# Mixture of experts followed by a stencil: order of the expert slots, y loads behind a counted wait, stencil buffers over dead memory

## The chip, the core and the metric

The kernel runs on one core of one Trainium2 chip. The metric is the device time of one execution in microseconds (us); lower is better. The core has five engines with a queue each: TensorE (PE in the rows; PEld is its weight load), VectorE (DVE), ScalarE (ACT), GpSimd (POOL) and SyncE (SP), which here only issues transfers.

## What is computed

A layer norm, a per-channel normalisation with a style, a top-2 mixture of 8 experts, and then one step of a stencil on the result, which is 8 images of 256 x 256. There are 2048 tokens of 256 channels, and an expert is 256 to 1024 to 256.

```python
probs = softmax(h_flat @ router_w)
gates, idx = top_k(probs, 2); gates = gates / gates.sum(-1)
hid  = relu(h_flat @ exp_w1[e] + exp_b1[e])
eout = hid @ exp_w2[e] + exp_b2[e]
f    = x + sum over the two experts of gate * eout
...
Af, Bf = A_grid * f, B_grid * f
df   = -(grad(Af[0], 1) + grad(Af[1], 2)) + 0.5 * (grad2(Bf[0], 1) + grad2(Bf[1], 2) + 2 mixed terms)
out  = maximum(f + df * dt, 0)
```

Each token goes to the two experts that it chose, so 4096 rows are multiplied. How many go to which expert depends on the inputs; the program is built for any numbers.

## The kernel before, in words

**Front.** About 55 us: norms, style, router, top-2. VectorE counts the rows of each expert and sorts them into columns of 128 rows. An expert with c rows takes `(c + 127) >> 8` pairs of columns and one single column if bit 7 of `c + 127` is set. Pairs are laid from column 0 up, singles from column 38 down; 39 columns are there, and those between the two ends are left empty. `t_end` holds the running sums of pairs and singles over the experts.

**Expert slots.** The columns are worked off in 23 slots of a fixed order, 16 of two columns (pairs) and 7 of one (singles). Before, every third slot is a single (`s % 3 == 2`), slot 2 holds column 32 and slot 22 holds columns 30 and 31. For each slot SP loads the expert's two weights (`load_w1`, `load_w2`), ScalarE and VectorE split weights and rows into a high and a low part (`split_*` on ScalarE, `low_*` on VectorE), GpSimd gathers the rows (`gather`), TensorE turns them (`turn`), multiplies (`layer1`, `layer2`), VectorE adds the bias (`finish`) and GpSimd scatters the result into `y_rows` in DRAM (`scatter`). A row of an empty place has a target outside of `y_rows` and is skipped.

The order is written out by hand for each engine, in order. TensorE's step k is `layer1(k + 1)`, `turn(k + 2)`, `layer2(k)`; VectorE's step k is `source(k + 2)`, `finish(k - 2)`, `low_w1(k + 1)`, the low parts of slot k, `low_w2(k)`. Slots 0 to 3 are straight code, 4 to 21 a loop of six slots taken three times, 22 straight code again.

**Stencil.** Four pairs of images g = 0 to 3. SP loads the two scattered rows of each token (`y_first` for g = 0 in four parts, `y_in` for the rest). For g = 0 VectorE adds them up (`add_up`, semaphore `t_f`); for g = 1 GpSimd (`plus`); for g = 2, 3 accumulating transfers that GpSimd issues (`add_y1`, `add_y2`), after ScalarE has multiplied them with the gates (`gated`). ScalarE scales the field into PSUM (`FD`), VectorE makes the products (`products`), GpSimd the centre (`center`, `merge`), TensorE sums over rows into PSUM (`own_rows`, `all_rows`, `added`, `next_rows`), ScalarE applies the final maximum and SP stores. Between the two parts stand these waits of SP:

```python
sp.wait_ge(l2_done, NS)
for par in range(2):
    sp.wait_ge(y_out[par], 16 * cols_of_parity(NS - 1 - par))
```

`y_out` counts the landed scatters of the even and the odd slots, so no y row is read before the last scatter has landed. The table of coefficients (`gr`, `edge_w`; semaphore `grids_ok`) is made by VectorE in one piece of code after the loop.

Of the kernel before, what the change touches and what calls it, by code (L numbers as in the profile page):

```python
# [7 lines left out]
ALU = mybir.AluOpType  # L8
# [50 lines left out]

LAST_BANKS = (0, 4)  # L60
# [77 lines left out]
def moe_then_stencil(nc, x, ids, dt, exp_w1, exp_b1, exp_w2, exp_b2, a_grid, b_grid, small, consts, out):  # L138
# [4 lines left out]
    with ctx:  # L143
# [27 lines left out]
        sent = sb("sent", [P, 1])  # L171

# [111 lines left out]
        with ExitStack() as phase:  # L284
            def own(name, shape, dt_=F32):
# [3 lines left out]
            Y1, Y2 = ([own(f"{n}_{g}", [P, 4 * D])[:, :] for g in range(NB // 2)] for n in ("t_y1", "t_y2"))  # L289
            F0, FV = ([own(f"{n}_0", [P, 4 * D])[:, :]] for n in ("t_f0", "t_f"))  # L290
            GG, GF, PA, PB, CC, U1, U2, PP, OUT = (
                [own(f"{n}_{par}", [P, 4 * D])[:, :] for par in range(2)]
                for n in ("t_keep", "t_kept", "t_a0f", "t_b2f", "t_d1b2f", "t_u1", "t_b0f", "t_pf", "t_out"))
# [52 lines left out]
        l2_half, y_half = sem("l2_half"), sem("y_half")  # L346
# [32 lines left out]
        def field(g):  # L379
            return FV[0] if g == 0 else x_sb[:, 4 * g:4 * g + 4, :].rearrange("p j d -> p (j d)")  # L380

        TURNS = 6
        FIRST, ROUNDS = 4, 3
        assert NS == FIRST + TURNS * ROUNDS + 1
# [11 lines left out]
        def single(k, m):  # L396
            return k // 3 if m is None else TURNS // 3 * m + k // 3 - TURNS // 3
# [18 lines left out]
        def _(sp):  # L416
# [59 lines left out]
            for k in range(NS - 2, NS):  # L476
# [44 lines left out]
            sp.wait_ge(hrows_out, 16 * (NJ + 1))  # L521


        @block.scalar
        def _(act):
# [131 lines left out]
            def step(k, m, last_slot=False):  # L657
                s, par = at_slot(k, m), k % 2
                e = act.value_load(e_idx[0:1, bass.DynSlice(s, 1)], min_val=0, max_val=E - 1)
# [19 lines left out]
                if k > 0:  # L679
# [9 lines left out]
            with act.Fori(1, ROUNDS + 1) as m:  # L689
                for k in range(FIRST, FIRST + TURNS):  # L690
                    step(k, m)
            step(NS - 1, None, last_slot=True)
# [9 lines left out]

            act.wait_ge(grids_ok, 1)
            act.wait_ge(l2_done, NS)
            act.wait_ge(y_ok, NS)
# [20 lines left out]
            keep(0)  # L726
            for g in range(NPAIR):
# [840 lines left out]
```

## Time and profile before

| what | value |
|---|---|
| time, median of 3 runs | 357.83 us (357.82 to 358.08) |
| span of the profiled execution (first to last instruction) | 356.3 us; its own time is not given beside it |
| busy: TensorE, VectorE, ScalarE, GpSimd | 304.0, 285.2, 252.6, 160.7 us |
| chain that ended last, by engine | TensorE 72%, VectorE 13%, DMA 6%, ScalarE 3% |
| chain, costliest lines | L1005 24%, L1032 19%, L1034 10% (the two layers of the experts) |
| TensorE's granted clock over the span | 0.951 of full speed |

How to read it: the chain of waits is followed back from the last instruction, at each step to what released it. For most of the time it lies on TensorE, in the slots; after the slots it goes through a scatter, the y loads, ScalarE, VectorE, GpSimd and accumulating transfers. The shares are averages over stages with different limits, so what counts here are the rows around the hand-over from the slots to the stencil, near 300 us.

### The profile page before, as it was taken

What the parts mean: (1) busy time and instruction counts of PE and PEld (TensorE: products, weight loads), DVE (VectorE), ACT (ScalarE), POOL (GpSimd) and SP (SyncE); (2) the same over time, 40 slices, a digit from 0 to 9 for tenths busy, and PEclk for the clock granted to TensorE, in tenths of its full rate; (3) what the DMA queues carried; (4) which work ended last, traced back from release to release, by engine and by line L of the source; (5) the groups of instructions that cost most, each with busy time, mean ns of one, the idle gap of its engine ahead of it and who ended that gap; (6) DMA issues with size and microseconds to landing.
All of it is one profiled execution on the core that took longest, in us unless ns stands there. A gap on an engine that the chain in (4) does not pass through costs nothing.

```text
span 356.3 us, 6562 instructions
## 1 busy us (share of the span) xinstructions
PE 304.0 (85%) x1963; PEld 264.1 (74%) x1963; DVE 285.2 (80%) x523; ACT 252.6 (71%) x465; POOL 160.7 (45%) x136
## 2 busy tenths in 40 slices
PE   1759133899999999999999999999999988467886
PEld 0648123899999999999999999999999978122334
DVE  4896773598899889988888988998898893299991
ACT  1688213796997899699699979969978870188421
POOL 2566306144345445543533554554354413287650
PEclk9999655899999999999999999999999999699999
DMA  7904355886677787766867886776784500596832
GB/s 270 379 7 127 110 225 168 312 265 218 213 256 264 269 278 254 263 198 244 281 205 261 266 294 208 247 242 224 229 266 152 158 3 30 171 300 118 179 103 77
DMA packets 49860, 74.27 MB, mean 208 GB/s; under 512 B 3349, under 2 KB 40751, under 8 KB 49712
## 3 DMA queue, kind: packets, MB, share of 16 engines
q1 hardware_dynamic: 45104, 62.29, 53.5%
q0 software_dynamic: 4368, 11.54, 10.6%
q10 hardware_dynamic: 368, 0.20, 0.2%
q8 instruction: 9, 0.15, 0.2%
q14 instruction: 11, 0.09, 0.1%
HBM read 63.51 MB, written 9.31 MB: 204 GB/s over the span
## 4 chain that ended last, share of the span: by engine, by line
PE 72%; DVE 13%; DMA 6%; ACT 3%; issue 3%; POOL 1%; SPq 1%; DVEq 0%; POOLq 0%; ACTq 0%
PE psum L1005 24%; PE psum L1032 19%; PE psum L1034 10%; PE psum L998 5%; PE psum L974 2%; PE psum L1000 2%; PE psum L1027 2%; DMA t_y<-y_rows 2%; PE psum L1069 1%; DMA x_sb<-t_y 1%; PE psum L913 1%; PE psum L924 1%; DMA x_sb<-in_x_dram 1%; PE psum L1068 1%; DVE t_d1b2f L1540 1%
## 5 line engine op out<-in xcount | busy, mean ns | idle before, releaser
L798 POOL DMA_INDIRECT gathered<-h_rows,src_cur x40 | 64.9, 1622 | 123.1 <-DVE src_cur L1336 103.3
L1032 PE MATMUL psum<-w_split,hid 128*128 128x512 f32 x296 | 106.7, 403 | 1.4 <-DVE y_sb L1388 1.4
L1005 PE MATMUL psum<-slot_h,w_split 128*128 128x256 f32 x768 | 97.4, 287 | 2.3 <-DVE slot_h L1353 1.5
L1005 PEld LDWEIGHTS psum<-slot_h,w_split 128*128 128x128 f32 x768 | 95.4, 195 | 3.5 <-issue 2.9
L1034 PE MATMUL psum<-w_split,hid 128*128 128x256 f32 x296 | 82.8, 280 | 0.0
L1347 DVE TENSOR_TENSOR w_split<-raw_b,w_split 128x2048 fp32r<-128x2048 f32 x23 | 52.7, 2292 | 19.6 <-ACT w_split L622 19.6
L1032 PEld LDWEIGHTS psum<-w_split,hid 128*128 128x128 f32 x296 | 55.6, 188 | 14.1 <-issue 1.7
L654 ACT ACTIVATE hid<-relu 128x512 fp32r<-128x512 f32 (+1 forms) x92 | 51.0, 590 | 16.4 <-DVE relu L1359 16.4
L811 POOL DMA_INDIRECT y_rows<-y_sb,dst_cur x39 | 48.7, 1249 | 28.6 <-issue 11.6
L645 ACT ACTIVATE relu<-psum,b_cur 128x256 f32<-128x256 f32 x128 | 53.6, 490 | 10.8 <-PE psum L1005 9.0
L1341 DVE TENSOR_TENSOR w_split<-raw_a,w_split 128x2048 fp32r<-128x2048 f32 x23 | 52.6, 2285 | 8.8 <-DMA gathered<-h_rows,src_cur 5.9
L1034 PEld LDWEIGHTS psum<-w_split,hid 128*128 128x128 f32 x296 | 55.9, 189 | 0.0
L615 ACT ACTIVATE w_split<-raw_a 128x2048 fp32r<-128x2048 f32 x23 | 44.8, 1946 | 12.2 <-DMA raw_a<-in_L_cond_exp_w_dram 12.2
L622 ACT ACTIVATE w_split<-raw_b 128x2048 fp32r<-128x2048 f32 x23 | 44.8, 1946 | 0.0
L1370 DVE TENSOR_TENSOR hid<-relu,hid 128x512 fp32r<-128x512 f32 x64 | 41.1, 683 | 0.4 <-ACT hid L654 0.3
L998 PE MATMUL psum<-slot_h,w_split 128*128 128x256 f32 x112 | 26.3, 331 | 0.0
L1000 PE MATMUL psum<-slot_h,w_split 128*128 128x128 f32 x112 | 24.9, 223 | 0.0
L642 ACT ACTIVATE relu<-psum,b_cur 128x128 f32<-128x128 f32 x56 | 17.4, 364 | 6.1 <-PE psum L1000 6.1
L1000 PEld LDWEIGHTS psum<-slot_h,w_split 128*128 128x128 f32 x112 | 21.4, 191 | 0.0
L998 PEld LDWEIGHTS psum<-slot_h,w_split 128*128 128x128 f32 x112 | 21.1, 188 | 0.3
L913 PE MATMUL psum<-cst,z 128*128 128x128 f32 x32 | 8.6, 429 | 12.6 <-DVE z L1159 12.6
L974 PE MATMUL psum<-cst,gathered 128*128 128x128 f32 x80 | 13.3, 282 | 6.1 <-DMA gathered<-h_rows,src_cur 6.1
(184 smaller groups left out, 395.3 us busy)
## 6 DMA issues: line engine op xcount, KB each, us to landing
raw_a<-in_L_cond_exp_w_dram SPq DMA_DIRECT2D x23, 1024.0 KB, 6.2
raw_b<-in_L_cond_exp_w_dram SPq DMA_DIRECT2D x23, 1024.0 KB, 5.6
t_y<-y_rows SPq DMA_DIRECT2D x6, 512.0 KB, 8.4
x_sb<-in_x_dram SPq DMA_DIRECT2D x4, 512.0 KB, 6.7
h_rows<-h_tok SPq DMA_DIRECT2D x16, 128.0 KB, 2.2
x_sb<-t_y POOLq DMA_DIRECT2D x4, 512.0 KB, 4.8
out_dram<-t_out SPq DMA_DIRECT2D x3, 512.0 KB, 3.0
b_all<-in_L_cond_exp_b_dram SPq DMA_DIRECT2D x1, 1024.0 KB, 10.4
```

Of the source, the lines that this page charges most:

```text
L615: act.activation(w_split[:, 0, par, 0, :], w1_raw[par], ACT.Copy).then_inc(w1_hi, 1)
L645: last = act.activation(relu[:, bank, i, :], banks[bank][:, ST * i:ST * i + ST], ACT.Relu, bias=bias)
L654: act.activation(hid[:, par, 0, 2 * bank:2 * bank + 2, 0:n], relu[:, bank, :, 0:n], ACT.Relu if width(k) == 1 else ACT.Copy).then_inc(hid_ ...
L798: pool.indirect_dma_start(out=gathered[:, par, t, :], out_offset=None, in_=h_rows, in_offset=bass.IndirectOffsetOnAxis(ap=src_cur[:, par, ...
L811: pool.indirect_dma_start(out=y_rows, out_offset=bass.IndirectOffsetOnAxis(ap=dst_cur[:, par, t:t + 1], axis=0), in_=y_sb[:, par, t, :], i ...
L998: pe.matmul(both, w_split[:, 0, par, 0, at:at + P], slot_h[:, par, :, k, 0:P], start=(k == 0), stop=False)
L1000: last = pe.matmul(both[:, 0, :], w_split[:, 0, par, 1, at:at + P], slot_h[:, par, 0, k, 0:P], start=False, stop=(k == KD - 1))
L1005: last = pe.matmul(banks[bank][:, ST * (blk % 2):ST * (blk % 2) + rows], w_split[:, 0, par, w, at:at + P], slot_h[:, par, h, k, 0:rows], s ...
L1032: pe.matmul(out.rearrange("p (w d) -> p w d", w=2), hid[:, par, 0, blk, P * t:P * t + P], w_split[:, 1, par, :, D * blk:D * blk + D], star ...
L1034: last = pe.matmul(out[:, 0:D], hid[:, par, 1, blk, P * t:P * t + P], w_split[:, 1, par, 0, D * blk:D * blk + D], start=False, stop=(blk = ...
L1341: dve.tensor_tensor(w_split[:, 0, par, 1, :], w1_raw[par], w_split[:, 0, par, 0, :].bitcast(F32), ALU.subtract).then_inc(w1_lo, 1)
L1347: dve.tensor_tensor(w_split[:, 1, par, 1, :], w2_raw[par], w_split[:, 1, par, 0, :].bitcast(F32), ALU.subtract).then_inc(w2_lo, 1)
```

## The change

It has five parts. (1) The slot order: singles at slots 2, 5, 8, 11, 14, 17 and 22, taken from column 38 down, so that slot 22 is column 32 and slot 21 is columns 30 and 31. (2) SP's wait ahead of the y loads: instead of `l2_done` and all scatters it waits for layer 1 of slot 21, the weight splits of slot 22, and a number of landed scatters per parity (`due_i`) that VectorE derives from `t_end`. A pair slot 21 counts only if there are 16 pairs or 8 singles, slot 22 only if there are 7 singles. (3) Slots 21 and 22 end in another way: layer 2 in the form with three products into half a bank (`late_layer2`), ScalarE copies out (`raw_out`), GpSimd adds the bias and scatters (`late_scatter`) ahead of its stencil work. (4) The stencil's buffers lie over memory that is dead early: y of g = 0, 1 over the raw layer-1 weights, y of g = 2, 3 and the first set of work buffers over the layer-1 splits and the raw layer-2 weights. `add_up` works in place in `x_sb`. (5) The loop runs twice instead of three times and slots 16 to 22 are straight code; the coefficient table (`grids`) is made ahead of VectorE's step 19 instead of after the loop; steps for a slot 23 that does not exist are left out.

```diff
+SINGLE_AT = (2, 5, 8, 11, 14, 17, 22)
+LATE = 21
 def width(s):
-    return 1 if s % 3 == 2 else TB
+    return 1 if s in SINGLE_AT else TB
 def first_col(s):
-    return ROWS + s // 3 if s % 3 == 2 else 2 * (2 * (s // 3) + s % 3)
+    before = sum(n < s for n in SINGLE_AT)
+    return NC - 1 - before if s in SINGLE_AT else TB * (s - before)
 def out_bank(s):
-    return (5, 6, 5)[s % 3]
+    return {21: 6, 22: 5}.get(s, (5, 6, 5)[s % 3])
...
-        FIRST, ROUNDS = 4, 3
+        FIRST, ROUNDS = 4, 2
+        LOOPED = FIRST + TURNS * ROUNDS
...
-            sp.wait_ge(l2_done, NS)
-            for par in range(2):
-                sp.wait_ge(y_out[par], 16 * cols_of_parity(NS - 1 - par))
+            sp.wait_ge(w1_hi, NS)
+            sp.wait_ge(w1_lo, NS)
+            sp.wait_ge(l1_done, BANKS * (LATE + 1))
+            sp.wait_ge(due_ok, 1)
+            due = []
+            for n in range(2):
+                before = 16 * cols_of_parity(LATE + n - 2)
+                due.append(sp.value_load(due_i[0:1, n:n + 1], min_val=before,
+                                         max_val=before + 16 * width(LATE + n)))
+            for n, par in enumerate((LATE % 2, 1 - LATE % 2)):
+                sp.wait_ge(y_out[par], due[n])
...
+            def raw_out(s):
+                par, w, bank = s % 2, width(s), out_bank(s)
+                act.wait_ge(l2_done, s + 1)
+                act.wait_ge(y_out[par], 16 * cols_of_parity(s - 2))
+                act.activation(y_sb[:, par, 0:w, :], psum[:, bank:bank + w, 0:D], ACT.Copy).then_inc(y_raw, 1)
...
             keep(0)
+            raw_out(LATE)
+            raw_out(LATE + 1)
+            act.wait_ge(y_raw, 2)
...
+            def late_scatter(s):
+                par, w, at = s % 2, width(s), first_col(s)
+                e = pool.value_load(e_idx[0:1, s:s + 1], min_val=0, max_val=E - 1)
+                pool.wait_ge(y_raw, s - LATE + 1)
+                pool.tensor_tensor(y_sb[:, par, 0:w, :], y_sb[:, par, 0:w, :],
+                                   b2_all[:, bass.DynSlice(e, 1), :].broadcast_to([P, w, D]),
+                                   ALU.add).then_inc(y_late, 1)
+                pool.wait_ge(y_late, s - LATE + 1)
+                for t in range(w):
+                    pool.indirect_dma_start(
+                        out=y_rows, out_offset=bass.IndirectOffsetOnAxis(ap=dst_i[:, at + t:at + t + 1], axis=0),
...
-            scatter(NS - 1, None, halves=True)
+            pool.wait_ge(l1_done, BANKS * NS)
+            for par in range(2):
+                pool.memset(NEXT[par][:, :], 0.0).then_inc(next_clear, 1)
+            late_scatter(LATE)
+            late_scatter(LATE + 1)
...
+            for k in range(LOOPED, LATE):
+                step(k, None)
+            layer1(LATE + 1, None)
+            late_layer2(LATE)
+            late_layer2(LATE + 1)
             pe.wait_ge(grid_in, 64)
-            pe.wait_ge(y_first[0][0], 16)
...
+            pairs_used, singles_used = t_end[0:1, 0, E - 1:E], t_end[0:1, 1, E - 1:E]
+            dve.tensor_scalar(used_f[:, 0:1], pairs_used, PAIRS - 0.5, 32.0, ALU.is_ge, ALU.mult)
+            dve.tensor_scalar(used_f[:, 1:2], singles_used, SINGLES + 0.5, 32.0, ALU.is_ge, ALU.mult)
+            link(dve.tensor_scalar(used_f[:, 2:3], singles_used, SINGLES - 0.5, 16.0, ALU.is_ge, ALU.mult))
...
+            dve.tensor_tensor(due_i[:, 0:1], due_f[:, :], used_f[:, 1:2], ALU.add).then_inc(due_ok, 1)
...
+                if k == NS - 1:
+                    low_w2(k, m)
+                elif k > 0:
                     low_w1(k + 1, m)
...
+            for k in range(LOOPED, NS):
+                if k == LATE - 2:
+                    grids()
+                dve_step(k, None)
+            dve.wait_ge(l1_done, BANKS * NS)
...
             for g in range(NPAIR):
+                if g == 1:
+                    dve.wait_ge(l2_done, NS)
                 products(g)
```

VectorE, around the end of the coefficient table (`gr` is its last product; `dst_cur`, `y_sb` belong to `finish`). Before:

```order
L1458 TENSOR_TENSOR edge_w<-edge_w,edge_t 128x16
L1459 COPY edge_w<-edge_w 128x2x16
L1460 TENSOR_SCALAR gr<-grid 128x512
L1461 TENSOR_SCALAR gr<-gr 128x1024
L1376 TENSOR_LOAD e_idx
L1376 ISA x2
L1380 COPY dst_cur<-dst_i 128x1
L1384 ISA
L1384 TENSOR_TENSOR y_sb<-psum,b_all 128x256
L1388 TENSOR_TENSOR y_sb<-y_sb,psum 128x256
```

and now:

```order
L1527 TENSOR_TENSOR edge_w<-edge_w,edge_t 128x16
L1528 COPY edge_w<-edge_w 128x2x16
L1529 TENSOR_SCALAR gr<-grid 128x512
L1530 TENSOR_SCALAR gr<-gr 128x1024
L1412 COPY src_cur<-src_i 128x2
L1452 TENSOR_LOAD e_idx
L1452 ISA x2
L1456 COPY dst_cur<-dst_i 128x1
L1460 ISA
L1460 TENSOR_TENSOR y_sb<-psum,b_all 128x256
L1464 TENSOR_TENSOR y_sb<-y_sb,psum 128x256
```

The table moved from behind the loop, ahead of the finish of slot 20, to ahead of step 19, where the finish of slot 17 (one column: `128x256`) stands behind it, and after that all of the low parts of slot 19.

GpSimd, from the last scatters to the stencil (with what each waits for). Before:

```order
L811 DMA y_rows<-y_sb,dst_cur 4096x256 [waits y_ok,dst_ok] x2
L811 DMA y_rows<-y_sb,dst_cur 4096x256
L811 DMA y_rows<-y_sb,dst_cur 4096x256 [waits y_half,dst_ok]
L811 DMA y_rows<-y_sb,dst_cur 4096x256 [waits y_ok]
L867 MEMSET t_next 128x512 x2
L859 TENSOR_TENSOR t_kept<-t_keep,t_f 128x1024 [waits t_keep,t_f]
L836 TENSOR_TENSOR x_sb<-x_sb,t_y_1 128x1024 [waits t_gated]
```

and now (the last two rows are the start of the second late scatter, whose add and single DMA follow, and then the same `t_kept` and `x_sb` rows):

```order
L849 DMA y_rows<-y_sb,dst_cur 4096x256 [waits y_ok,dst_ok]
L849 DMA y_rows<-y_sb,dst_cur 4096x256
L887 MEMSET t_next 128x512 [waits l1_done]
L887 MEMSET t_next 128x512
L857 TENSOR_LOAD e_idx
L857 ISA x2
L859 ISA [waits y_raw]
L859 TENSOR_TENSOR y_sb<-y_sb,b_all 128x512
L864 DMA y_rows<-y_sb,dst_i 4096x256 [waits y_late]
L864 DMA y_rows<-y_sb,dst_i 4096x256
L857 TENSOR_LOAD e_idx
L857 ISA x2
```

Ahead of the first stencil product (`t_kept`) there now stand two bias adds, two register loads and three DMA issues that wait for ScalarE's copies (`y_raw`).

SP, ahead of the y loads (`t_y`). Before:

```order
L448 ISA x2
L451 ISA [waits w2_lo,w2_hi]
L451 DMA raw_b<-in_L_cond_exp_w_dram 128x8x256
L487 DMA t_y_0<-y_rows 128x2x256 [waits y_out1,y_out0,l2_done]
L487 DMA t_y_0<-y_rows 128x2x256 x3
L491 DMA t_y_1<-y_rows 128x4x256 x2
```

and now:

```order
L468 ISA [waits w2_lo,w2_hi]
L468 DMA raw_b<-in_L_cond_exp_w_dram 128x8x256
L506 TENSOR_LOAD due_i [waits l1_done,due_ok,w1_lo,w1_hi]
L506 ISA x2
L506 TENSOR_LOAD due_i
L506 ISA x2
L512 DMA t_y_0<-y_rows 128x2x256 [waits y_out0,y_out1]
L512 DMA t_y_0<-y_rows 128x2x256 x3
L516 DMA t_y_1<-y_rows 128x4x256 x2
L516 DMA t_y_2<-y_rows 128x4x256 x2
```

The wait for `l2_done` is gone; the loads wait for `y_out` alone, against numbers that two register loads fetch beforehand.

## Rows read from the trace of the kernel before

**Rows 1.** Windows: us, then busy us of PE, PEld, DVE, ACT, POOL; clock, DMA share, GB/s.

```profile
273.60:301.70 28.10, 26.57 (x199) 25.11 (x198) 21.54 (x39) 16.62 (x29) 8.13 (x7) 1.00 0.22 61
301.70:313.00 11.30, 5.23 (x8) 2.15 (x8) 3.83 (x9) 2.21 (x3) 2.16 (x4) 0.70 0.59 171
```

**Rows 2.** Timeline of TensorE around the last slots: start us, us, line, count, [idle before].

```profile
290.09 0.47 PE L1032 MATMUL psum<-w_split,hid 128*128 128x512 f32 x1 [1.45 <-DVE y_sb L1388]
...
295.71 5.90 PE L1027 MATMUL psum<-w_split,hid 128*128 128x256 f32 x48
```

**Rows 3.** Chain that ended last, from the last scatter on: start us, us, what.

```profile
302.86 2.10 DMA y_rows<-y_sb,dst_cur
...
305.01 0.38 SPq L487
...
306.45 5.65 DMA t_y<-y_rows
...
313.11 0.70 ACT psum L739
...
325.56 4.61 DMA x_sb<-t_y
```

**Rows 4.** DMA queue in the window 302.8 to 305 us: packets, MB, share.

```profile
q0 software_dynamic: 48, 0.00, 1.4%
```

**Rows 5.** Timeline of TensorE, slots 18 to 20.

```profile
252.16 5.92 PE L1005 MATMUL psum<-slot_h,w_split 128*128 128x256 f32 x48
257.93 0.38 PE L974 MATMUL psum<-cst,gathered 128*128 128x128 f32 x2
...
263.79 0.28 PE L998 MATMUL psum<-slot_h,w_split 128*128 128x256 f32 x1
```

**Rows 6.** Chain in an earlier round: the layer 1 of a single, then a turn of four.

```profile
82.10 0.12 PE psum L998
...
85.75 0.45 PE psum L974 x4
```

**Rows 7.** Timeline of VectorE: two finishes, a weight split, the coefficient table's start and end.

```profile
256.10 0.42 DVE L1388 TENSOR_TENSOR y_sb<-y_sb,psum 128x256 f32<-128x256 f32 x1
...
264.49 0.16 DVE L1336 COPY src_cur<-src_i 128x2 int32 x1
...
265.35 0.69 DVE L1388 TENSOR_TENSOR y_sb<-y_sb,psum 128x512 f32<-128x512 f32 x1
...
276.96 2.28 DVE L1341 TENSOR_TENSOR w_split<-raw_a,w_split 128x2048 fp32r<-128x2048 f32 x1
...
285.92 0.17 DVE L1448 TENSOR_SCALAR dt_n<-dt_b 128x8 f32<-128x8 f32 x1
...
289.01 0.14 DVE L1380 COPY dst_cur<-dst_i 128x1 int32<-128x1 int32 x1
```

**Rows 8.** Timeline of GpSimd: a scatter beside a weight split, a late scatter, the first stencil product.

```profile
277.92 2.20 POOL L811 DMA_INDIRECT y_rows<-y_sb,dst_cur  x1 [0.44 <-issue]
...
299.61 0.98 POOL L811 DMA_INDIRECT y_rows<-y_sb,dst_cur  x1 [0.30 <-DVE y_sb L1394]
...
313.16 2.36 POOL L859 TENSOR_TENSOR t_kept<-t_keep,t_f 128x1024 f32<-128x1024 f32 x1 [8.32 <-DVE t_f L1484]
```

**Rows 9.** DMA issues in the window 298 to 300.6 us: count, us to landing.

```profile
y_rows<-y_sb,dst_cur POOLq DMA_INDIRECT x2, 2.4
```

**Rows 10.** Timeline from 315 us: GpSimd's two adds, four TensorE rows, an accumulating transfer.

```profile
315.50 4.88 POOL L836 TENSOR_TENSOR x_sb<-x_sb,t_y 128x1024 f32<-128x1024 f32 x2
...
317.87 1.88 PE L1069 MATMUL psum<-t_b0f,cst 128*128 128x512 f32 x4
...
320.34 0.99 POOL L840 DMA_DIRECT2D x_sb<-t_y  x1
```

**Rows 11.** Timeline of VectorE at the start of the products of g = 2.

```profile
331.59 1.22 DVE L1523 TENSOR_TENSOR psum<-gr,psum 128x1016 f32<-128x1016 f32 x1 [0.17 <-ACT psum L739]
```

**Rows 12.** Timeline of VectorE ahead of the first slot.

```profile
55.88 2.29 DVE L1341 TENSOR_TENSOR w_split<-raw_a,w_split 128x2048 fp32r<-128x2048 f32 x1 [2.75 <-POOL sent L820]
```

More of the change, by code:

```diff
@@ L475, in _ @@
                     load_w2(k, m)
-            for k in range(NS - 2, NS):
+            for k in range(LOOPED - 1, NS):
                 if k < NS - 1:
@@ L678, in step @@
                 high(k, m, 3)
-                if k > 0:
+                if k > 0 and not last_slot:
                     split_w2(k, m)
@@ L691, in _ @@
                     step(k, m)
+            for k in range(LOOPED, NS - 1):
+                step(k, None)
             step(NS - 1, None, last_slot=True)
@@ L827, in _ @@
                     scatter(k - 2, m)
-            scatter(NS - 3, None)
-            scatter(NS - 2, None)
-            scatter(NS - 1, None, halves=True)
+            for k in range(LOOPED, NS):
+                if k + 2 < NS:
+                    gather(k + 2, None)
+                scatter(k - 2, None)
+            pool.wait_ge(l1_done, BANKS * NS)
+            for par in range(2):
+                pool.memset(NEXT[par][:, :], 0.0).then_inc(next_clear, 1)
+            late_scatter(LATE)
+            late_scatter(LATE + 1)
             def plus(g, c):
@@ L864, in merge @@
                 pool.tensor_tensor(PP[g % 2], PP[g % 2], GF[g % 2], ALU.add).then_inc(t_s_pool, 1)
-            for par in range(2):
-                pool.memset(NEXT[par][:, :], 0.0).then_inc(next_clear, 1)
             center(0)
@@ L1021, in layer2 @@
                 for t in range(width(k)):
[L1022 to L1023 removed]
+                    out = banks[out_bank(k) + t]
                     for blk in range(FB):
[L1025 to L1031 removed]
                         pe.matmul(out.rearrange("p (w d) -> p w d", w=2), hid[:, par, 0, blk, P * t:P * t + P],
@@ L1036, in layer2, with late_layer2 @@
                                          start=False, stop=(blk == FB - 1))
-                    if halves and t == 0:
-                        last.then_inc(l2_half, 1)
+                last.then_inc(l2_done, 1)
+            def late_layer2(s):
+                par = s % 2
+                pe.wait_ge(w2_hi, s + 1)
+                pe.wait_ge(w2_lo, s + 1)
+                pe.wait_ge(hid_lo, BANKS * (s + 1))
+                pe.wait_ge(y_ok, LATE)
+                for t in range(width(s)):
+                    out, n = banks[out_bank(s) + t][:, 0:D], 0
+                    for blk in range(FB):
+                        for h, w in PARTS:
+                            last = pe.matmul(out, hid[:, par, h, blk, P * t:P * t + P],
+                                             w_split[:, 1, par, w, D * blk:D * blk + D],
+                                             start=(n == 0), stop=(n == 3 * FB - 1))
+                            n += 1
                 last.then_inc(l2_done, 1)
@@ L1042, in step @@
                 layer1(k + 1, m)
-                turn(k + 2, m)
+                if m is not None or k + 2 < NS:
+                    turn(k + 2, m)
                 layer2(k, m)
@@ L1389, in right @@
                                              psum[:, out_bank(k) + t0:out_bank(k) + t1, D:2 * D], ALU.add)
-                if halves:
-                    for t, (done, out) in enumerate(((l2_half, y_half), (l2_done, y_ok))):
-                        dve.wait_ge(done, 1 if t == 0 else s + 1)
-                        dve.tensor_tensor(y_sb[:, par, t:t + 1, :],
-                                          banks[LAST_BANKS[t]][:, 0:D].rearrange("p (t d) -> p t d", t=1),
-                                          bias, ALU.add).then_inc(out, 1)
-                    return
                 dve.wait_ge(l2_done, s + 1)
```

123 lines of the change are left out of this document (63 added, 60 removed).

## The prediction, made before the changed kernel was run

> **What bounds the kernel now.** I read the chain of waits first, then the windows by stage, then the timelines of the engines around 300 us. In the slots TensorE bounds: from 273.60 to 301.70 us it is busy for 26.57 of 28.10 us [rows 1], and the one gap in it is 1.45 us ahead of layer 2 of slot 21, where it waits for a finish of VectorE that stands behind the coefficient table [rows 2]. Layer 2 of slot 22 ends at 295.71 + 5.90 = 301.61. From there the chain leaves TensorE: the last scatter is issued at 302.86 and lands 2.10 us later, at 304.96; the first y load goes out at 305.01; the last of the four first parts lands at 306.45 + 5.65 = 312.10; ScalarE scales the second half of the field at 313.11 [rows 3]. So 11.5 us pass between the last multiply and the stencil's start, and TensorE does only 5.23 us of work in that window, at a granted clock of 0.70 [rows 1]. That hand-over is what the change shortens. Behind 313.11 VectorE's products, GpSimd's adds and the accumulating transfers alternate in the chain until 356.3; the change leaves their work as it is.
>
> **Does the counted wait let go early?** Counting the reference's top-2 choices for these inputs gives 797, 619, 522, 517, 472, 607, 224 and 338 rows for the eight experts: 3+2+2+2+2+2+1+1 = 15 pairs and 6 singles. Pair 15 (columns 30, 31) and the seventh single (column 32) are empty, so no extra count is due for slots 21 and 22. The trace bears out half of it: the last scatter before, of column 31, moved 48 packets with 0.00 MB [rows 4]. So the loads wait for the scatter of slot 20.
>
> **When does that scatter land?** Slots up to 17 keep their kinds and places, so I start from TensorE's row at 257.93, the end of layer 1 of slot 19. The steps, from rows: a turn of four 0.45 and layer 1 of a single 85.75 - 82.10 = 3.65 [rows 6]; layer 1 of a pair 257.93 - 252.16 = 5.77; a turn of two 0.22 (taken as half of the four); layer 2 of a pair 263.79 - 258.15 = 5.64 [rows 5]; the late form of layer 2 5.90 for 48 rows, so 2.95 for 24 [rows 2].
> Slot 20 is now a pair, so its turn ends at 258.38. Layer 2 of slot 18 then waits for the finish of slot 17, which ended at 256.10 + 0.42 and now has the table ahead of it: 289.01 - 285.92 = 3.09 us [rows 7], so 259.61. That is a stall of 1.23, in place of the 1.45 removed. Then: layer 2 of 18 to 265.25, layer 1 of 20 to 271.02, turn 271.47, layer 2 of 19 to 277.11, layer 1 of 21 to 282.88, turn 283.10, layer 2 of 20 to 288.74, layer 1 of 22 to 292.39, late layer 2 of 21 to 298.29, of 22 to 301.24. VectorE is late by up to 3 us in step 19, but four pairs in a row give it back: its step 20 began 264.49 - 257.93 = 6.56 us after the end of a pair's layer 1, and that layer 1 alone with its layer 2 takes TensorE 11.4.
> TensorE's end is thus nearly the old one; the gain is in what no longer waits for it. VectorE's step 21 ends at 282.88 + 6.56 = 289.44. The finish takes 265.35 + 0.69 - 264.49 = 1.55 [rows 7], so y of slot 20 is ready at 290.99. GpSimd issues its two scatters then, but at that moment VectorE begins the weight split of slot 22, 2.28 us. An issue beside such a split took 2.20 us and ended 0.88 after it (277.92 + 2.20 against 276.96 + 2.28), another 0.98 [rows 7, 8]. So the first issue ends at 293.27 + 0.88 = 294.15, the second begins 0.30 later, and 2.4 us after its start it has landed [rows 9]: 296.85. The first y load goes out at 296.90 instead of 305.01, **8.11 us earlier**.
> The Trainium skill (GPSIMD Engine Reference, Specifications) says that GpSimd's SBUF interfaces are shared with VectorE and contended by VectorE instructions with two SBUF inputs; the weight split has two, and the 2.20 against 0.98 agrees. If the issue were not held, the loads would go out 2.2 us sooner, and the sum would be 349.3 instead of 349.7, since GpSimd would bind then (below).
>
> **What else must be there by then?** All y loads move by the same 8.11, so the field is added up in time for ScalarE at 305.00. The others that meet there: TensorE's opening rows for the first pair, 1.88 for four such rows at full clock [rows 10], end at 301.24 + 1.88 = 303.12. ScalarE's two copies out end near 301.8 (about 0.6 each, by its 0.70 for a 128 x 512 copy [rows 3]) and the first half of the field near 302.5. GpSimd, late scatter of 21: from 298.9, an add of 512 elements at half of 4.88 / 2 [rows 10], so 1.22, then two issues of 0.98 with gaps of 0.30, to 302.7; of 22: 0.61, a gap and an issue, to about 304.6. Its first stencil product began at 313.16 [rows 8], which moves to 305.05. So it has about 0.45 us to spare.
> The rest keeps its distances. GpSimd's lead matters there: its two adds end at 315.50 + 4.88, the first accumulating transfer goes out at 320.34 [rows 10], the second at 325.56 and lands 4.61 later [rows 3], and VectorE has only 0.17 us of idle ahead of the products of g = 2 [rows 11], so GpSimd and VectorE are level in that stage.
> **What I cost at nothing.** VectorE's six operations for the counts: ahead of its first weight split it stands still for 2.75 us [rows 12], and six small operations with three waits fit, at most some 1.2 us; without that cover they would be paid in full. SP's two register loads: SP is free from 282.88, 14 us before the loads are due. The loop's third round as straight code issues the same instructions, and the moved buffers and the in-place adds issue as many as before. The dropped slot 23 lay inside the old stall. The two clears that GpSimd now does ahead of the late scatters fall between 295.4 and 298.9, where it waits for ScalarE.
>
> **Sum.** 356.3 - 8.1 = 348.2 us of span. The median of the runs lies 357.83 - 356.3 = 1.53 above that span, which I keep: **349.7 us**. Less than 0.2% (0.7 us) could not be told from no change. The bounds of the three uncertain terms: the stall of the table is 0 (if layer 2 of 18 finds its finish done) to the whole 3.09; I take 1.23, as the rows give it. The hold of the first issue is 0 to 1.2 and its knock-on; I take the whole, since the nearest row is the same pair of instructions. GpSimd's three late issues and register loads take nothing more than 0.98 each, or up to 2.20 each if VectorE's adds hold them too, 3.7 in all; I take nothing, since the VectorE operation beside the held issue is one of 2048 elements, and these are of 256.
>
> **Rivals.** *GpSimd becomes the bound.* While it issues the late scatters, VectorE adds up the field in eight operations that read y and x from SBUF. If each of the three issues is stretched as in [rows 8], GpSimd reaches its first stencil product up to 3.7 - 0.45 = 3.2 us late, and the accumulating transfers pass it on: up to 352.9, about 351.3 if half of it is met. For it: the row of 2.20. Against: the adds come one by one as loads land and are short. The rule of the Trainium skill (GPSIMD Engine Reference, Specifications) speaks for this rival, since these adds have two SBUF inputs as well. *No stall at the table.* If layer 2 of slot 18 does not wait, TensorE, the scatter and the late scatters all move by 1.23: 348.5, and somewhat less if the first issue is also not held. For it: VectorE is busy for 21.54 of 28.10 us in that window [rows 1], so it has room. Against: the finish that it delays is waited for at once. *The wait does not let go (slower).* If slot 21 or 22 held rows, from 16 pairs or 7 singles on, the loads would wait for the last late scatter: issue at about 303.6, landing 2.1 later, first load at 305.75, 0.74 later than now: 358.6. The counts, one short on both sides, and the empty scatter speak against it; a wrong count would do the same. A slot 22 whose split parts come late, so that TensorE ends late, would cost what it is late, less about 2.
>
> **How the numbers follow.** Forecast 0.50 (349.0 to 350.4); GpSimd bound 0.22 (350.4 to 352.9); no stall 0.20 (347.8 to 349.0); slot 22 late 0.05 (351 to 353); the wait does not let go 0.03. The range goes to 347.7 below, and to 352.6 above, which leaves out the last tenths of the GpSimd case, the late slot's end and the slower case. Faster is all but the last, with a little left for a loss that I have not seen: 0.96; the slower case 0.03; level 0.01.
>
> **What would show it.** In the profile after: a stall of about 1.2 us on TensorE at layer 2 of slot 18 behind VectorE's finish; late layer 2 ending near 301.2; the first y load near 296.9, ahead of that end; a scatter issue of slot 20 near 3 us beside the weight split; the first stencil product of GpSimd near 305.0 and ScalarE's second half near 305.0; idle of VectorE ahead of later products still some tenths. It is wrong if the y loads go out after 300 us, if TensorE ends beyond 303, or if GpSimd's first product comes over 1 us after the field is there.

## The result, and the profile after

The changed kernel takes **353.73 us** (median of four runs, 352.53 to 354.00) against 357.82 us (357.70 to 358.08) before: a ratio of 0.9875, 95% interval 0.9857 to 0.9893. It is faster by 4.1 us; the forecast was 8.1 us (349.7 us), and the measured time lies above the stated range, which ended at 352.6. Measured again beside the experiments, the same kernel had a ratio of 0.9846 (0.9814 to 0.9877), 352.64 against 357.85 us. So about half to two thirds of the forecast gain came.

The profiled execution took 353.71 us with a span of 351.9 us (before: 356.3). SP's timeline has this row for the first y loads (start us, us, queue, line, operation, count):

```profile
297.71 1.91 SPq L512 DMA_DIRECT2D t_y<-y_rows  x4
```

and the view of TensorE's waits between 238 and 300 us this one (for what: us in total, times, longest):

```profile
PE psum L1081 <- DVE y_sb L1464: 1.2, 1, 1.2
```

They go out at 297.71 instead of 305.01 [rows 3], ahead of the end of TensorE's late layer 2 at about 302.0, and the stall at layer 2 of slot 18 is there with 1.2 us. So the wait does let go early and the table costs what the forecast says. Part of the gain is lost behind that. The chain that ended last, from the late layer 2 on (start us, us, engine or transfer, what it makes, line):

```profile
293.36 5.82 PE psum L1099 x48
299.20 0.61 ACT y_sb L739
299.99 1.30 POOL y_sb L859
...
303.38 1.22 POOL y_rows L864
304.62 0.99 POOL y_sb L859
...
306.37 0.99 POOL y_rows L864
307.37 2.38 POOL t_kept L918
309.75 2.33 POOL x_sb L895
312.12 0.43 issue
312.55 3.35 POOL x_sb L895
315.90 4.69 DMA x_sb<-t_y
...
321.14 4.62 DMA x_sb<-t_y
```

Before, the chain went from the last scatter over the y loads to ScalarE's second half of the field [rows 3]. Now it doesn't touch the loads: from ScalarE's copy of slot 21 (L739) it goes through GpSimd alone, from the bias add for slot 21 (L859) over its scatters (L864) to the first stencil product (L918), the two field sums of g = 1 (L895) and the first accumulating transfer. GpSimd's timeline shows the same with what it waited for (in brackets: idle before, and who ended it):

```profile
299.99 1.29 POOL L859 TENSOR_TENSOR y_sb<-y_sb,b_all 128x512 f32<-128x512 f32 x1 [2.79 <-ACT y_sb L739]
302.07 1.00 POOL L864 DMA_INDIRECT y_rows<-y_sb,dst_i  x1 [0.79 <-POOL y_sb L859]
303.38 1.22 POOL L864 DMA_INDIRECT y_rows<-y_sb,dst_i  x1 [0.30 <-issue]
304.62 0.98 POOL L859 TENSOR_TENSOR y_sb<-y_sb,b_all 128x256 f32<-128x256 f32 x1
306.37 0.99 POOL L864 DMA_INDIRECT y_rows<-y_sb,dst_i  x1 [0.78 <-POOL y_sb L859]
307.37 2.38 POOL L918 TENSOR_TENSOR t_kept<-t_keep,x_sb 128x1024 f32<-128x1024 f32 x1
309.68 2.38 POOL L895 TENSOR_TENSOR x_sb<-x_sb,t_y 128x1024 f32<-128x1024 f32 x1
312.55 3.40 POOL L895 TENSOR_TENSOR x_sb<-x_sb,t_y 128x1024 f32<-128x1024 f32 x1 [0.48 <-POOL x_sb L895]
315.90 0.98 POOL L899 DMA_DIRECT2D x_sb<-t_y  x1
```

Two brackets matter: 0.79 and 0.78 us between a bias add and the first scatter that waits for it. And the two field sums of g = 1 took 4.88 us together before [rows 10]; now they fill 309.68 to 315.95, with a hole of 0.48 us and a second sum of 3.40. VectorE's side of it, with the eight field sums (L1554) first:

```profile
300.51 1.46 DVE L1554 SCALAR_TENSOR_TENSOR x_sb<-t_y,gates,x_sb 128x256 f32<-128x256 f32 x2 [2.97 <-DMA t_y<-y_rows]
302.87 3.41 DVE L1554 SCALAR_TENSOR_TENSOR x_sb<-t_y,gates,x_sb 128x256 f32<-128x256 f32 x6 [0.91 <-DMA t_y<-y_rows]
...
312.53 1.21 DVE L1610 TENSOR_TENSOR t_d1b2f<-t_b2f 128x1016 f32<-128x1016 f32 x1
313.78 3.25 DVE L1612 TENSOR_TENSOR t_u<-t_d1b2f,t_a0f 128x1024 f32<-128x1024 f32 x1
```

The field is complete at 302.87 + 3.41 = 306.28, so GpSimd, free at 307.37, comes 1.09 us late for it. The first accumulating transfer goes out at 315.90 instead of 320.34 [rows 10]: 4.44 us sooner, and the span is 4.4 us shorter. What GpSimd gains there is the whole gain.

### The profile page after: what moved, and what is told of

The parts are those of the page before. It is cut to its first block, busy times and chain, and to the rows that moved or that the text cites. A ratio compares the mean times of both kernels' runs of the same rounds, so it can differ in the third digit from the quotient of the medians.

```text
span 351.9 us, 6424 instructions
## 1 busy us (share of the span) xinstructions
PE 304.7 (87%) x1969; PEld 264.9 (75%) x1969; DVE 287.5 (82%) x522; ACT 253.9 (72%) x467; POOL 165.0 (47%) x137
## 4 chain that ended last, share of the span: by engine, by line
PE 72%; DVE 9%; DMA 5%; ACT 5%; POOL 4%; issue 3%; SPq 0%; POOLq 0%; DVEq 0%; ACTq 0%
PE psum L1062 25%; PE psum L1081 19%; PE psum L1083 10%; PE psum L1055 5%; DMA x_sb<-t_y 3%; PE psum L1031 2%; PE psum L1057 2%; PE psum L1099 2%; POOL x_sb L895 2%; PE psum L1137 1%; PE psum L970 1%; DMA x_sb<-in_x_dram 1%; PE psum L981 1%; ACT w_split L649 1%; PE psum L1136 1%
## 5 line engine op out<-in xcount | busy, mean ns | idle before, releaser
L838 POOL DMA_INDIRECT gathered<-h_rows,src_cur x39 | 63.8, 1637 | 119.3 <-DVE src_cur L1412 99.5
L1081 PE MATMUL psum<-w_split,hid 128*128 128x512 f32 x288 | 104.1, 403 | 1.2 <-DVE y_sb L1464 1.2
L1083 PE MATMUL psum<-w_split,hid 128*128 128x256 f32 x288 | 80.8, 281 | 0.0
L1081 PEld LDWEIGHTS psum<-w_split,hid 128*128 128x128 f32 x288 | 54.1, 188 | 13.7 <-issue 1.4
L849 POOL DMA_INDIRECT y_rows<-y_sb,dst_cur x36 | 47.6, 1322 | 26.5 <-DVE y_sb L1464 15.3
L1083 PEld LDWEIGHTS psum<-w_split,hid 128*128 128x128 f32 x288 | 54.5, 189 | 0.0
L1429 DVE TENSOR_TENSOR slot_h<-psum,slot_h 128x512 fp32r<-128x512 f32 (+1 forms) x23 | 14.0, 608 | 6.0 <-ACT slot_h L656 5.6
```

What stands on the lines that cost most here:

```text
L838: pool.indirect_dma_start(out=gathered[:, par, t, :], out_offset=None, in_=h_rows, in_offset=bass.IndirectOffsetOnAxis(ap=src_cur[:, par, ...
L849: pool.indirect_dma_start(out=y_rows, out_offset=bass.IndirectOffsetOnAxis(ap=dst_cur[:, par, t:t + 1], axis=0), in_=y_sb[:, par, t, :], i ...
L1081: pe.matmul(out.rearrange("p (w d) -> p w d", w=2), hid[:, par, 0, blk, P * t:P * t + P], w_split[:, 1, par, :, D * blk:D * blk + D], star ...
L1083: last = pe.matmul(out[:, 0:D], hid[:, par, 1, blk, P * t:P * t + P], w_split[:, 1, par, 0, D * blk:D * blk + D], start=False, stop=(blk = ...
```

## The experiments

Theory G: GpSimd's work for the late slots 21 and 22 (two adds, three scatters) stands ahead of its first stencil product and sets the end. Rival L: the loads and the field set the end, and GpSimd only shows in the chain.

To compare profiles of which the slots ran at other times, I count from the end of VectorE's finish of slot 20 (y of slot 20 is ready) to four later points: SP's first y load, the end of the field sums, the start of GpSimd's first stencil product, and its first accumulating transfer. Each number is a difference of two rows of that run's timelines; the forecast's are its own figures (296.90, about 305.0, 305.05 and 320.34 - 8.11 = 312.23, less 290.99). The last column is the median of all runs of a kernel, while the distances come from one of them, in e5 the longest (353.74), so the two columns need not differ by the same.

| kernel | load | field complete | first product | first accumulating transfer | median us |
|---|---|---|---|---|---|
| forecast | 5.91 | 14.0 | 14.06 | 21.24 | 349.7 |
| changed kernel | 6.06 | 14.63 | 15.72 | 24.25 | 353.73 |
| e5, the same again | 6.04 | 14.54 | 15.65 | 24.17 | 352.64 |
| e1, no late work | 6.05 | 13.93 | 14.02 | 21.19 | 350.18 |
| e6, adds only | 6.05 | 14.07 | 14.15 | 21.34 | 350.99 |
| e7, issues only | 6.05 | 13.96 | 14.05 | 21.23 | 350.46 |
| e3, late bias on VectorE | 6.04 | 14.49 | 14.57 | 22.50 | 351.01 |
| e4, table late | 6.05 | 14.45 | 15.94 | 24.07 | 351.61 |
| e10, no counting | 6.06 | 15.10 | 15.66 | 23.12 | 352.46 |
| e12, split last | 4.67 | 12.78 | 16.17 | 24.12 | 352.86 |
| e13, three edits | 4.66 | 13.24 | 13.33 | 20.58 | 348.31 |

**e1: without GpSimd's late work.**

```
-            late_scatter(LATE)
-            late_scatter(LATE + 1)
```

(and SP's last wait, at the end of the program, counts no scatters of these two slots)

> Left out: GpSimd's bias add and scatters of the two late slots 21 and 22, which are empty with these inputs. Theory G (GpSimd sets the end: it comes free of this work at 307.36, while the field is complete at 306.28): its first stencil product starts at about 306.3 instead of 307.37, so the end comes 1.1 us sooner, or up to 2.4 us sooner if the second field sum on GpSimd (3.40 us instead of 2.37) then escapes the VectorE work it ran beside: 351.3 to 352.7 us. Rival L (the later slots and loads and VectorE's own chain set the end; GpSimd only shows up in the chain): unchanged within 0.3 us, 353.4 to 354.0 us.

Measured 350.18 us (349.77 to 351.27; ratio to before 0.9795, 0.9765 to 0.9824). That is 1.1 us below the range of theory G, which was reckoned from 353.7, and far from rival L; against the control of 352.64 (e5) it is 2.5 us. GpSimd's timeline of this run:

```profile
304.58 2.35 POOL L916 TENSOR_TENSOR t_kept<-t_keep,x_sb 128x1024 f32<-128x1024 f32 x1 [8.48 <-DVE x_sb L1552]
306.92 4.87 POOL L893 TENSOR_TENSOR x_sb<-x_sb,t_y 128x1024 f32<-128x1024 f32 x2
311.75 0.99 POOL L897 DMA_DIRECT2D x_sb<-t_y  x1
```

The first product starts when the field is complete (304.49), the two sums follow without a hole or a stretch, and the distances 14.02 and 21.19 are the forecast's. So the forecast is what this kernel would do if GpSimd had nothing late to do.

**e2: waits for constants that take in slots 21 and 22.**

```
-                sp.wait_ge(y_out[par], due[n])
+                sp.wait_ge(y_out[par], 16 * cols_of_parity(LATE + n))
```

(SP's two register loads go with it)

> Undoes the counted wait alone: SP waits for the constants that take in slots 21 and 22. Both theories: the y loads leave about 2.1 us after GpSimd's last late scatter (ends 307.36), near 309.5, against 305.01 before the change, so the end comes some 4 to 4.5 us behind that of before: 361 to 362.8 us. The difference to the changed kernel is what the counted wait is worth with this order. If the wait were worth nothing here, it would stay at 353.7 us.

Measured 360.99 us (ratio 1.0082, 1.0056 to 1.0107); the first y load goes out at 308.09, the first product starts at 316.22. That is the lower end of what was expected. The new order with a full wait is 3.2 us slower than the kernel before; the counted wait is worth 8.35 us against the control's 352.64. It also gives a price for the prediction's rival "The wait does not let go", which was put at 358.6.

**e3: the late bias on VectorE.** VectorE adds it straight from PSUM, in `add_up`; ScalarE's copies and GpSimd's adds go.

```
-                pool.wait_ge(y_raw, s - LATE + 1)
-                pool.tensor_tensor(y_sb[:, par, 0:w, :], y_sb[:, par, 0:w, :],
...
+                pool.wait_ge(y_ok, s + 1)
...
             def add_up():
                 for i in range(2):
+                    late_finish(LATE + i)
```

> The same computation; the bias of slots 21 and 22 is added by VectorE straight from PSUM (slot 21 ahead of its field sums, slot 22 between the two halves), so ScalarE copies nothing out and GpSimd only issues three scatters. Theory G: GpSimd is free near 305.5 instead of 307.36 and starts its first product when the field is complete, which the extra VectorE operation (about 0.4 us) puts at 306.7: 0.6 to 2.0 us sooner, 351.7 to 353.1 us. Rival L: VectorE has 0.4 to 1.1 us more to do ahead of the field, so 354.1 to 354.8 us.

Measured 351.01 us (0.9807, 0.9779 to 0.9834), 0.7 us below what theory G asked and 1.6 below the control. GpSimd's last issue ends at 304.26 + 0.98 = 305.24, level with the field (305.19), and the first product starts at 305.27.

**e4: the table behind the last slot.**

```
-                if k == LATE - 2:
-                    grids()
                 dve_step(k, None)
+            grids()
```

(on ScalarE the wait for the table and `keep(0)` move behind the copy of slot 21)

> VectorE's table of the stencil moves from ahead of slot 19's step to its idle time behind the last slot; ScalarE's first use of it moves behind slot 21's copy. Both theories: TensorE's wait of 1.2 us at layer 2 of slot 18 goes, late layer 2 ends 1.2 us sooner (near 300.8 instead of 302.0), loads and GpSimd's late work with it: 352.5 us (352.2 to 352.9). If VectorE has less idle time there than the trace shows (2.97 us), the field sums start late and the gain is lost: 353.5 us or more.

Measured 351.61 us (0.9832, 0.9805 to 0.9859), 1.0 us below the control where 1.2 was expected; that is under the expected range, as the 352.5 was reckoned from the first measurement of the changed kernel. TensorE has no wait left in the last slots. The distances to the first product and transfer stay those of the changed kernel (15.94 and 24.07): moving all of it sooner leaves GpSimd as late as it was.

**e5: the changed kernel again**, with no edit.

> The changed kernel, unaltered, as the control of this group. Its time should be that of its first measurement, 353.7 us within its spread (352.5 to 354.0). The profiles so far place the same early work up to 1.1 us apart from run to run (the first copy of token rows between 28.4 and 29.5 us, ahead of every edit); if that is what made the slots 0.8 us later than forecast, this profile may show them at another place again.

352.64 us (352.11 to 353.74); the profiled execution took 353.74. The profile is within 0.1 us of the first one at every point of the table.

**e6: the adds without the issues**, and **e7: the issues without the adds**.

```
 e6
-                pool.wait_ge(y_late, s - LATE + 1)
-                for t in range(w):
-                    pool.indirect_dma_start(
...
 e7
-                pool.tensor_tensor(y_sb[:, par, 0:w, :], y_sb[:, par, 0:w, :],
...
-                pool.wait_ge(y_late, s - LATE + 1)
```

(in e6 SP's last wait changes as in e1)

> Left out: GpSimd's three scatters of the late slots; its two bias adds stay. Theory A (the adds run beside VectorE's field sums and stretch them, 4.87 us for the eight instead of 3.47, and the issues then add GpSimd's own lateness of 1.1 us): the field stays late, only the 1.1 us goes: 352.2 to 353.0 us. Theory B (only the length of GpSimd's own queue counts, the stretch is worth nothing): as without any late work, 350.2 to 351.2 us.

> Left out: GpSimd's two bias adds for the late slots; its three scatters stay and wait for ScalarE's copies. Theory A: the eight field sums take about 3.5 us again, the scatters are over by about 303.6, before the field is complete (near 304.9), so nearly all of what the late work costs goes: 350.3 to 351.6 us. Theory C (the issues cost the time, by their 0.98 to 1.22 us each or by stretching VectorE's sums): 352.5 us or more.

Measured 350.99 us (350.31 to 351.84) and 350.46 us (349.92 to 350.97). The adds alone move the first product by 0.13 against e1 (14.15 to 14.02), the issues alone by 0.03; both together move it by 1.70 (15.72). So theory A falls by e6 and theory C by e7: neither half has the price. Theory B, that the length of GpSimd's own queue counts, fits both runs: each half of the work fits under the loads and the field sums, and the two in a row do not. The adds do stretch the field sums (1.40 + 2.96 us in e6, 0.88 + 2.59 in e1), but with time to spare that comes to 0.14 us.

**e8: e3 and e4 together.** The edits are those two.

> The same computation, with both of the edits that gained: the late bias on VectorE and the table behind the last slot. If the gains add up (2.7 by the one, 1.2 from the stall at layer 2 of slot 18 by the other): 349.6 to 350.4 us. If VectorE is now the bound ahead of the field (table, then slot 21's bias 0.69, then sums), some 0.7 us of that is lost: 350.4 to 351.2 us.

Measured 349.81 us (349.53 to 350.22; 0.9775, 0.9746 to 0.9805), inside the first range.

**e9: the kernel before, profiled again**, with no edit.

> The kernel before, unaltered, for a second profile of it. If the 0.8 us by which the slots ran later than forecast is what executions differ by, this profile places its early work elsewhere too (the first copy of token rows was at 29.07, the first layer 1 of slot 3 at 100.70 and of slot 18 at 243.16). If all of it comes from the change, the copy is at 29.1 and layer 1 of slot 18 at 243.2 within 0.1 us.

One run, 359.45 us. Its copy of token rows is at 29.80 (29.07 in the first profile), and its table starts at 287.61 us; in the first profile that was 285.92 [rows 7]. Two executions of one kernel differ by 1.7 us there, so the 0.7 by which slot 20 was late against the forecast (291.65 against 290.99) needs no cause in the change. That the change has no part in it is not shown.

**e10: the counting undone.**

```
-            pairs_used, singles_used = t_end[0:1, 0, E - 1:E], t_end[0:1, 1, E - 1:E]
...
-                sp.wait_ge(y_out[par], due[n])
+                sp.wait_ge(y_out[par], 16 * cols_of_parity(LATE + n - 2))
```

> Undoes the counting alone: VectorE's six small operations and SP's two register loads go, and SP waits for the constants up to slot 20, which is what the count comes to with these inputs. The prediction costs the counting at nothing (VectorE then waits for the first weight split anyway): as the changed kernel, 352.6 to 353.8 us. If the counting costs its own 0.7 us or more: 352.2 us or less, with the first low weight split starting 0.3 us or more nearer to the gather's end.

Measured 352.46 us (352.02 to 352.86), 0.2 us below the control and inside its spread, though a little outside the range asked. VectorE's first low weight split starts at 56.35 with 2.75 us of idle ahead of it, as before [rows 12]; with the counting it was 56.19 in the changed kernel. The counting is covered, as costed. In the profile of this run the first product comes at the control's distance (15.66), but the first accumulating transfer 1.05 us sooner than there (23.12 against 24.17); the last section has the reason.

**e12: the weight split of slot 22 last in its step.**

```
-                if k == NS - 1:
-                    low_w2(k, m)
-                elif k > 0:
+                if 0 < k < NS - 1:
```

(and the call at the end of the step now includes the last one)

> One edit to the changed kernel: the low weight split of slot 22 goes to the end of its step. By the prediction's rows the first scatter issue of slot 20 then takes 0.98 instead of 2.38 us and the y loads leave about 1.4 us sooner. Theory G (GpSimd's late work sets the end): the loads leave sooner and the end does not move, 352.4 to 353.9 us. Rival L (loads and field set the end): 351.0 to 352.2 us.

Measured 352.86 us (352.80 to 353.15), the control's time. The run that separates the theories best; its GpSimd, SP and VectorE rows:

```profile
291.79 0.98 POOL L849 DMA_INDIRECT y_rows<-y_sb,dst_cur  x1 [8.18 <-DVE y_sb L1464]
...
295.58 1.91 SPq L512 DMA_DIRECT2D t_y<-y_rows  x4
...
302.81 0.88 DVE L1552 SCALAR_TENSOR_TENSOR x_sb<-t_y,gates,x_sb 128x256 f32<-128x256 f32 x2 [0.43 <-DMA t_y<-y_rows]
...
307.08 2.39 POOL L918 TENSOR_TENSOR t_kept<-t_keep,x_sb 128x1024 f32<-128x1024 f32 x1
...
312.28 2.80 POOL L895 TENSOR_TENSOR x_sb<-x_sb,t_y 128x1024 f32<-128x1024 f32 x1 [0.48 <-ACT t_y L760]
```

The scatter issue takes 0.98 instead of 2.38 us, the load goes out 1.4 us sooner after y of slot 20, the field is complete 1.85 us sooner (12.78 against 14.63), and the first product still starts 0.45 us later (16.17 against 15.72). That lateness is a side effect of the edit: ScalarE waits for all weight splits ahead of its first stencil rows, so its copy of slot 21 starts 8.15 us after y of slot 20 (299.06 - 290.91) instead of 7.55, and GpSimd's queue with it. Loads and field came sooner, and the end did not move: rival L falls.

One bracket needs care: it names ScalarE's L760 ahead of the second sum, and by it the chain of this run leads back over the field to the loads. The second sum waits only for the gated rows of g = 1, which are the first eight rows of L760 and end at 307.64; its 0.48 us of idle are the same as in the changed kernel, where the bracket names GpSimd's own first sum.

**e11 and e13: three edits at once.** Both have e3 and e12. e11 has the table in two pieces ahead of the first slot; e13 has it in two halves ahead of steps 18 and 19.

```
 e13
+                if k == LATE - 3:
+                    grids_1()
                 if k == LATE - 2:
-                    grids()
+                    grids_2()
```

> The same computation, with three edits together: the late bias on VectorE, the table in two pieces in VectorE's idle times ahead of the first slot, and the low weight split of slot 22 at the end of its step, so that it doesn't hold the first scatter issue of slot 20. From the sum of late bias and late table (349.8 us), y loads leave some 1.4 us sooner; the field is complete near 302.9 instead of 304.1, and GpSimd's last issue ends just ahead of it: 348.0 to 349.2 us. If ScalarE or VectorE in the stencil set the end by then, it stays at 349.4 to 350.0.

> The same computation with the three causes of the missing gain taken away at once: slot 21's and 22's bias on VectorE (GpSimd issues only), the low weight split of slot 22 at the end of its step (scatter issue not held), and the table in two halves, ahead of steps 18 and 19, each shorter than the 2 us that TensorE's layer 2 can spare. If these causes are all that stood between the forecast and the result: y loads leave 2.6 us sooner than in the changed kernel, no wait at layer 2 of slot 18, field complete near 303, time 348.0 to 349.2 us. If something else holds the end (ScalarE's copies, VectorE's products, GpSimd's second field sum): 349.5 to 350.5 us, no better than late bias and late table together.

e11 took 350.14 us (349.25 to 350.79), outside both ranges and not better than e8: one operation of the table took 2.90 us where it takes 0.42 elsewhere (below), VectorE's first maximum of the router, right behind it, began at 38.93 us instead of 37.0, and ScalarE's first weight split at 54.22 instead of 52.19. e13 took **348.31 us** (347.40 to 349.20; ratio 0.9726, 0.9706 to 0.9745), 10 us faster than before and the best kernel here. It has no wait of TensorE in the last slots, the load 4.66 and the first product 13.33 us after y of slot 20.

## Why the prediction was wrong

- **Slots 21 and 22 empty, the wait lets go after slot 20: right.** The loads left 4.4 us ahead of the first late scatter's issue (297.71 and 302.07); e2 shows that the wait is what the gain hangs on (8.35 us).
- **The table stalls TensorE at layer 2 of slot 18: right**, 1.2 against 1.23. e8 and e13 took it away.
- **The first scatter issue is held by the weight split: right.** It ended 0.86 us after the split, forecast 0.88, and the first load is 6.06 us after y of slot 20, forecast 5.91. But the issue took 2.38 us and not the "near 3 us" of the signs: it began 0.88 us after y of slot 20 was ready, a gap that the forecast left out and the split covered. Without the hold (e12) the issue took 0.98, and the load came 1.4 us sooner and not 2.2.
- **The field moves with the loads: nearly.** 14.0 forecast, 14.63 measured, 13.93 without the late work. The last six field sums took 3.41 us instead of 2.59 (e1), beside GpSimd's second issue and second add. The adds alone put the field at 14.07 (e6), the issues alone at 13.96 (e7); that the second add costs this because the issues push it into the last sums is read from the profiles, and not tested by itself. The prediction took nothing for such a stretch of the sums; its rival has only the issues stretched.
- **GpSimd has about 0.45 us to spare: this step failed.** It was forecast free 13.6 us after y of slot 20 (304.6) and came free after 15.72, 1.09 us after the field; over 1 us is the prediction's own sign of being wrong. The 2.1 us it lacked: 0.78 to 0.79 between an add and its issue, twice, where it put 0.30 (1.0 in all); a second add of 0.98 for 0.61 and an issue of 1.22 for 0.98 (0.6); a first add that began 8.34 after y of slot 20 and not 7.91 (0.4), and took 0.07 longer. The largest of these, the gap, was read from the wrong row: the 0.30 of [rows 8] is that of an issue right behind another one. In the same trace an issue for which GpSimd stood waiting began 0.78 us after the add that it waited for (301.66 + 0.42 to 302.86; the bracket counts from GpSimd's own last instruction):

```profile
301.66 0.42 DVE L1394 TENSOR_TENSOR y_sb<-psum,b_all 128x256 f32<-128x256 f32 x1 [2.35 <-PE psum L1027]
...
302.86 0.98 POOL L811 DMA_INDIRECT y_rows<-y_sb,dst_cur  x1 [0.98 <-DVE y_sb L1394]
```

  In e2, where VectorE had nothing to do beside them, the gaps are the same (0.79 and 0.78), the second add took 0.74 and the second issue 0.97. So the gaps are not contention, and of the 2.1 us about 0.5 is (0.24 and 0.25). The rival "GpSimd becomes the bound" (0.22) came true, and its mechanism was only half right: not the issues were stretched much, but the queue of adds, gaps and issues was longer than the field's loads. Its upper end of 352.9 was passed, too.
- **The rest keeps its distances: failed too, by 1.35 us.** From the first product to the first accumulating transfer it was 7.18 us before [rows 8, 10] and 8.53 after; without that, 353.73 would be 352.4, just inside the range. Two things are in it: the hole of 0.48 us between the two field sums, and the second sum's 3.40 us, as it met VectorE's last subtractions of g = 0. e2 and e10 have the hole and not the stretch and take 7.48 and 7.46 us, so the hole comes to about 0.3 us and the stretch to about 1.05. Why there is a hole stays open.
- **Costs taken as nothing: right** for the counting (e10). The slots' 0.7 us is inside what two profiles of the kernel before differ by.

The account against the forecast's 312.23 for the first accumulating transfer: slots 0.66; first product 1.66 (some 0.6 because the field is complete later, the rest because GpSimd comes 1.09 after it); from there to the transfer 1.35. Together 3.67, which is 315.90 - 312.23. The gain of 4.4 in the span is what is left of 8.1.

## What to carry to other kernels

When a wait ends sooner, write down for each engine behind it the whole queue that stands ahead of its first use of the data, with the gap that the trace shows for that kind of wait (here 0.78 us, and not the 0.30 of an issue behind another), and treat a slack that is smaller than the terms you have rounded away as none: here 0.45 us against 2.1. A transfer made early is worth only as much as the slowest engine that must also be there; here adds and scatters for two empty slots held back GpSimd's first accumulating transfer by 3 us (24.2 against 21.19), and either half of that work would have cost under 0.2 us there. An idle stretch of VectorE was not free for an operation put into it while GpSimd worked beside it (e11).

## What the runs showed of the hardware

**A scatter issue that waits for its rows.** On GpSimd 0.78 to 0.79 us passed between a 256- or 512-element add and an indirect issue that waits for it, in all six profiles that have both (the changed kernel's, e2, e4, e5, e10, e12), against 0.30 between two issues. It is much the same when another engine makes the rows: 0.88 us after VectorE's finish of slot 20 (290.96 + 0.69 to 292.53), 0.77 after ScalarE's copy in e7 (299.09 + 0.60 to 300.46). A GpSimd add waited only 0.19 us for the same copy in the changed kernel (299.20 + 0.60 to 299.99).

**GpSimd and VectorE take turns.** In the changed kernel VectorE's L1610 starts at 312.53 and GpSimd's second sum at 312.55; the sum takes 3.40 us instead of 2.36, and L1612, which starts at 313.78, takes 3.25 instead of 1.23 and ends 1.08 after the sum (317.03 and 315.95). In e10 the sum was 0.54 us ahead of the first subtraction, and then the sum kept its length and VectorE waited:

```profile
312.64 2.35 POOL L889 TENSOR_TENSOR x_sb<-x_sb,t_y 128x1024 f32<-128x1024 f32 x1 [0.48 <-POOL x_sb L889]
...
313.18 2.89 DVE L1596 TENSOR_TENSOR t_d1b2f<-t_b2f 128x1016 f32<-128x1016 f32 x1
316.11 1.23 DVE L1598 TENSOR_TENSOR t_u<-t_d1b2f,t_a0f 128x1024 f32<-128x1024 f32 x1
```

In these two profiles the one that was there first did not wait. It cost VectorE 1.7 us here, and in the changed kernel VectorE 2.0 and GpSimd 1.0. By these two profiles, 0.02 us behind or 0.54 us ahead made the difference of 1.05 us that e10 shows in the table. The Trainium skill (SBUF — State Buffer, Who interferes with whom) says that a VectorE instruction with two inputs in SBUF and a GpSimd instruction that reads SBUF exclude each other for the whole instruction, by issue order; these rows agree. What happened to the second sum is thus a lost turn.

**A one-input operation was held as well.** In e11 the first pieces of the table ran beside GpSimd's iota:

```profile
34.90 0.68 DVE L1277 TENSOR_TENSOR gr<-grid 128x512 f32<-128x512 f32 x1
35.50 0.69 DVE L1278 TENSOR_TENSOR gr<-grid 128x512 f32<-128x512 f32 x1
36.10 2.90 DVE L1279 TENSOR_SCALAR gr<-grid 128x512 f32<-128x512 f32 x1
...
34.56 4.17 POOL L797 IOTA row_of<- 128x4096 f16 x1
```

The two operations with two inputs kept 0.68 us; the multiplication of one input by a number took 2.90 instead of 0.42 and ended just after the iota, at 39.00 against 38.73. The iota reads nothing. The same section of the Trainium skill has both: two SBUF inputs collide only with a GpSimd instruction that reads SBUF, and tensor_scalar in a two-port mode collides with any. The rows agree if this operation ran in such a mode; its 0.42 us elsewhere, against 0.68 with two inputs, points that way.

**Open.** Why GpSimd pauses 0.48 us between its two sums in the profiles of the changed kernel, e2, e4, e5, e10 and e12 and not in the others is not known. These are the six with both the adds and the scatters in GpSimd's queue; being late for the field is not the reason, as in e2 GpSimd stood idle for 9.32 us ahead of its first product and paused all the same. Nor was a kernel tried in which late slots in use scatter behind the stencil's first product, since the y loads of such inputs would wait for them.
